# Feed-forward matmuls as two interleaved 64-row halves, weighted sums in runs of 16, in a fused attention and feed-forward layer

**Profiler page.** How to read it: one execution, slowest core, us unless ns; L and a number is a source line. 1 busy time by engine, 2 the same in 40 slices (tenths; PEclk the granted TensorE clock), 3 DMA queues, 4 the chain that set the end, 5 groups by cost and what they waited for, 6 DMA issues and landing times.

```text
span 3255.4 us, 43127 instructions; the slowest of 8 cores (3174.0 to 3255.4 us)
## 1 busy us (share of the span) xinstructions
PE 2835.4 (87%) x13722; PEld 1170.9 (36%) x13722; DVE 1447.4 (44%) x2588; ACT 1586.8 (49%) x2429; POOL 382.9 (12%) x689
## 2 busy tenths in 40 slices
PE   1976889999999996999789999799799799998769
PEld 0432334444444442333233333233333233333324
DVE  3554434431000003666555656456456466665532
ACT  2443322221111124777557776477576577766510
POOL 0000111110000000001220001220002210012200
PEclk9998999999999998999899999899899899999879
DMA  9845653695545539768996669996769996769994
GB/s 212 225 140 147 137 121 94 120 159 113 104 91 116 108 91 117 142 131 187 192 211 146 153 133 185 194 210 131 123 154 205 203 193 138 147 147 226 206 178 149
DMA packets 716269, 502.88 MB, mean 154 GB/s; under 512 B 613713, under 2 KB 650834, under 8 KB 700114
## 3 DMA queue, kind: packets, MB, share of 16 engines
q0 software_dynamic: 62048, 273.26, 38.7%
q1 hardware_dynamic: 654002, 226.86, 37.9%
HBM read 367.97 MB, written 119.54 MB: 150 GB/s over the span
## 4 chain that ended last, share of the span: by engine, by line
PE 55%; DMA 19%; DVE 11%; issue 5%; SPq 5%; ACT 3%; POOL 1%; DVEq 1%; ACTq 0%; POOLq 0%
PE ps L401 13%; PE ps L362 13%; DMA facc<-stg 9%; PE ps L461 7%; PE ps L445 6%; PE ps L344 5%; PE ps L345 5%; PE ps L391 4%; DVE e L706 3%; SPq L972 3%; PE ps L422 2%; DMA xt<-xin 2%; DMA at<-e 2%; DVE st L597 2%; SPq L948 2%
## 5 line engine op out<-in xcount | busy, mean ns | idle before, releaser
L552 ACT ACTIVATE e<-ps,bias_sb 128x1024 bf16<-128x1024 f32 x1024 | 1140.3, 1114 | 612.5 <-PE ps L447 559.0
L401 PE MATMUL ps<-xb,gu 128*128 128x512 bf16 x2816 | 741.0, 388 | 10.6 <-DMA gu<-gu 9.4
L706 DVE SCALAR_TENSOR_TENSOR e<-e,cc,e 128x1024 bf16<-128x1024 bf16 x512 | 634.9, 1280 | 14.2 <-DVE cc L701 1.2
L344 PE MATMUL ps<-xb,wk 128*128 128x512 bf16 x1280 | 501.3, 392 | 79.0 <-DMA xb<-xnat 66.7
L345 PE MATMUL ps<-xb,wk 128*128 128x512 bf16 x1280 | 500.4, 391 | 0.0
L362 PE MATMUL ps<-wv,xb 128*128 128x512 bf16 x2048 | 444.0, 380 | 0.0
L461 PE MATMUL ps<-at,vb 128*128 128x256 bf16 x2048 | 327.2, 285 | 109.2 <-DMA at<-e 58.9
L391 PE MATMUL ps<-hb,dn 128*128 128x512 bf16 x1408 | 390.2, 402 | 36.8 <-DMA dn<-dn 33.1
L445 PE MATMUL ps<-kb,qd 64*128 64x512 bf16 x1024 | 407.5, 398 | 14.7 <-ACT e L552 14.6
L447 PE MATMUL ps<-kb,qd 64*128 64x512 bf16 x1024 | 407.8, 398 | 0.0
L401 PEld LDWEIGHTS ps<-xb,gu 128*128 128x128 bf16 x2816 | 252.6, 99 | 278.9 <-issue 96.8
(11 more groups left out here) (96 smaller groups left out, 1688.0 us busy)
## 6 DMA issues: line engine op xcount, KB each, us to landing
gu_c<-gu POOLq DMA_DIRECT2D x34, 1024.0 KB, 9.0
gu<-gu_c POOLq DMA_DIRECT2D x34, 1024.0 KB, 7.0
xt<-xin SPq DMA_DIRECT2D x32, 1024.0 KB, 6.2
facc<-stg POOLq DMA_DIRECT2D x128, 256.0 KB, 7.2
stg<-facc POOLq DMA_DIRECT2D x96, 256.0 KB, 5.9
dn<-dn POOLq DMA_DIRECT2D x64, 352.0 KB, 6.8
wk<-wkq POOLq DMA_DIRECT2D x16, 1024.0 KB, 17.5
k_s<-eo POOLq DMA_DIRECT2D x64, 256.0 KB, 4.3
```

What stands on the lines that cost most here:

```text
L344: t.matmul(ps[:, b0, :], wkb[w % 4][:, k, 0:128], xk, start=k == 0, stop=k == 15)
L401: m = t.matmul(bank, gub[c % 2][:, s, k, :], xb[0][:, k, qh * 512:qh * 512 + 512], start=k == 0, stop=k == 15)
L552: s.activation(dst, ps[:, b0:b0 + 2, :], AF.Exp, bias=bias_sb[:, bc:bc + 1], scale=0.125, accum_out=dcol[:, tau % 8, n % 8:n % 8 + 1]).the ...
L706: v.scalar_tensor_tensor(e1p, e2b[:, (4 * tau + i) % 6, :], cc[:], e1p, ALU.mult, ALU.add).then_inc(s_comb, 1)
```

**Starting point.**

| what | value |
|---|---|
| time, median of 3 | 3247.77 us (3226.79 to 3259.9) |
| the profiled execution | 3257.03 us, span 3255.4 us |
| spans of the cores | 3174.0 to 3255.4 us, mean granted clock 0.948 to 0.959 |
| PE busy | 2835.4 us (87%) |
| ACT busy | 1586.8 us (49%), 1140.3 of it in L552 (1114 ns each) and 198.9 in its accumulator reads (194 ns each) |
| DVE busy | 1447.4 us (44%) |
| DMA | 502.88 MB, mean 154 GB/s |
| L344 idle before | 79.0 us, 66.7 of it for xb<-xnat |
| 128x256 matmuls of L461 | 2048, 285 ns mean |
| from about 1240 us | the slots of attention and feed-forward |

**Reference program.**

```
xn = layernorm(x)                            # x: 2 x 4096 x 2048, f32
q, k, v = xn @ Wq.T, xn @ Wk.T, xn @ Wv.T    # 16 heads, each with two q/k parts of 64
q, k = rope(q), rope(k)
p1, p2 = softmax(q1 @ k1.T / 8), softmax(q2 @ k2.T / 8)
attn = p1 @ v - lam * (p2 @ v)
attn = attn * rsqrt(mean(attn**2) + 1e-5) * gamma * (1 - LAMBDA_INIT)
g = (xn @ gate_w.T) * gate_s                 # 5632 wide
u = (xn @ up_w.T) * up_s
ffn = ((silu(g) * u) @ down_w.T) * down_s
out = x + attn @ Wo.T + ffn
```

**Patch.**

- Each feed-forward matmul of 128 rows is split into two of 64 rows, at the two row positions of the array. PE issues, per step, the lower half of job n and the upper half of job n-1, which go to different PSUM banks; the two halves of one job follow each other by one job.
- The weighted sum of a pair is issued as 2 runs of 16 matmuls, in slots 0 and 3 of 16, and those slots have no feed-forward steps. The links of the root-mean-square chain are moved to other slots (PE 56 to 52 and 61 to 58, DVE 54 to 51, 57 to 52 and 62 to 60, counted in a cycle of 32).
- In the first stage the loads of x are issued by GpSimd ahead of time rather than by SyncE between the transposes; a tile is normalized after a job's own work rather than ahead of it; statistics run one tile further ahead; the first weight loads come in another order.
- The down weights are cast to bf16 into `dn_c` during the value projections and loaded from there; 16 rather than 34 gate and up blocks are cast beforehand.

```diff
-LOOK = 2
-PRE = 10
+PRE = 28
...
 def pv_of_slot(n):
-    if n < 30 or (n - 30) // 16 >= NPAIR or (n - 30) % 16 >= 8:
+    if n < 30 or (n - 30) // 16 >= NPAIR or (n - 30) % 16 not in (0, 3):
         return None
-    return (n - 30) // 16, (n - 30) % 16
...
-JEND = np.cumsum(JSTEPS)
+NJOB = len(JOBS)
+PSTEPS = [max(JSTEPS[n] if n < NJOB else 0, JSTEPS[n - 1] if n > 0 else 0) for n in range(NJOB + 1)]
+PEND = np.cumsum(PSTEPS)
+JEND = PEND[1:] + 1
 TOTAL_STEPS = int(JEND[-1])
 
 
 def step_plan():
     pv = sum(1 for n in range(FEND) if pv_of_slot(n) is not None)
-    f = (TOTAL_STEPS + 2.0 * pv) / FEND
+    f = TOTAL_STEPS / (FEND - pv)
     cum, acc = [], 0.0
     for n in range(FEND):
-        acc += f - (2.0 if pv_of_slot(n) is not None else 0.0)
+        acc += f if pv_of_slot(n) is None else 0.0
...
-XSLOT = [(i % 5 if i < 20 else i % 2) for i in range(NT)]
+XSLOT = [i % 5 for i in range(25)] + [0, 1, 3, 0, 1, 0, 1]
+TILES_AT = [[4], [5], [6, 7]] + [[n + 5] if n + 5 < NT else [] for n in range(3, NJ)]
...
+    dn_c = nc.dram_tensor("dn_c", [16, 128, 5632], BF16, kind="Internal").ap()
...
-    xt = [at(f"xt{i}", [128, E], F32, (Y0 + i * 8 * KB) if i < 2 else X0 + 64 * KB + (i - 2) * 8 * KB)
-          for i in range(5)]
+    xt = [at(f"xt{i}", [128, E], F32, off) for i, off in enumerate(
+        (Y0, Y0 + 8 * KB, X0 + 64 * KB, X0 + 80 * KB, X0 + 88 * KB))]
...
+        def ffn_half(j, k, lo):
+            kind, g, i, qh = JOBS[j]
+            bank = ps[:, 4 + j % 3, :]
+            rows = slice(lo, lo + 64)
+            if kind == "down":
+                w = dnb[(g * 16 + i) % 3][rows, k, :]
+                x = hb[rows, k, qh * 512:qh * 512 + 512]
+            else:
+                w = gub[(g * GCH + i) % 2][rows, 0 if kind == "gate" else 1, k, :]
+                x = xb[qh][rows, k, :]
+            return t.matmul(bank, w, x, start=lo == 0 and k == 0, stop=lo == 64 and k == JSTEPS[j] - 1,
+                            tile_position=(lo, 0))
+
         def ffn():
-            for j, (kind, g, i, qh) in enumerate(JOBS):
-                bank = ps[:, 4 + j % 3, :]
-                if j >= 3:
-                    t.wait_ge(s_free, j - 2)
-                else:
-                    t.wait_ge(s_vc, NV)
-                    t.wait_ge(s_max, NJ)
-                if kind == "down":
-                    d = g * 16 + i
-                    t.wait_ge(dn_in[d % 3], 16 * (d // 3 + 1))
-                    for k in range(GCH):
-                        if k == GCH - 1:
-                            t.wait_ge(s_free, LAST_GATE[g] + 1)
-                        elif k == 0:
-                            t.wait_ge(s_free, LAST_GATE[g] - 1)
-                        m = t.matmul(bank, dnb[d % 3][:, k, :], hb[:, k, qh * 512:qh * 512 + 512],
-                                     start=k == 0, stop=k == GCH - 1)
-                        if k == GCH - 1:
-                            m.then_inc(s_ffn, 1)
-                        yield
-                else:
-                    c = g * GCH + i
-                    t.wait_ge(gu_in[c % 2], 16 * (c // 2 + 1))
-                    s = 0 if kind == "gate" else 1
-                    for k in range(16):
-                        m = t.matmul(bank, gub[c % 2][:, s, k, :], xb[0][:, k, qh * 512:qh * 512 + 512],
-                                     start=k == 0, stop=k == 15)
-                        if k == 15:
-                            m.then_inc(s_ffn, 1)
-                        yield
+            behind = None
+
+            def upper(j, k):
+                if k == 0:
+                    t.wait_ge(s_half, j + 1)
+                m = ffn_half(j, k, 64)
+                if k == JSTEPS[j] - 1:
+                    m.then_inc(s_ffn, 1)
+
+            for n in range(NJOB + 1):
+                if n < NJOB:
+                    kind, g, i, qh = JOBS[n]
+                    if n >= 3:
+                        t.wait_ge(s_free, n - 2)
+                    else:
+                        t.wait_ge(s_vc, NV)
+                        t.wait_ge(s_max, NJ)
+                    if kind == "down":
+                        d = g * 16 + i
+                        t.wait_ge(dn_in[d % 3], 16 * (d // 3 + 1))
+                        t.wait_ge(s_free, LAST_GATE[g] - 1)
+                    else:
+                        c = g * GCH + i
+                        t.wait_ge(gu_in[c % 2], 16 * (c // 2 + 1))
+                for k in range(PSTEPS[n]):
+                    if n < NJOB and k < JSTEPS[n]:
+                        if JOBS[n][0] == "down" and JOBS[n][3] == 1 and k == GCH - 1:
+                            t.wait_ge(s_free, LAST_GATE[JOBS[n][1]] + 1)
+                        m = ffn_half(n, k, 0)
+                        if k == JSTEPS[n] - 1:
+                            m.then_inc(s_half, 1)
+                    if behind is not None:
+                        upper(*behind)
+                    behind = (n - 1, k) if n > 0 and k < JSTEPS[n - 1] else None
+                    yield
+            upper(*behind)
+            yield
...
-                for b in range(part * 4, part * 4 + 4):
+                for b in range(part * 16, part * 16 + 16):
                     m = t.matmul(ps[:, 7, (p % 2) * 256:(p % 2) * 256 + 256], vb[h % 2][:, b, :],
                                  atb[p % 2][:, b, :], start=b == 0, stop=b == 31)
-                if part == 7:
+                if part == 1:
                     m.then_inc(s_pv, 1)
-            if n >= 56 and (n - 56) % 32 == 0 and (n - 56) // 32 < NG:
-                G = (n - 56) // 32
+            if n >= 52 and (n - 52) % 32 == 0 and (n - 52) // 32 < NG:
+                G = (n - 52) // 32
                 t.wait_ge(s_sqa, G + 1)
                 for q in range(4):
                     m = t.matmul(ps[:, 7, q:q + 1], sqa[:, q * 128:q * 128 + 128], ones128[:, 0:1],
                                  start=True, stop=True)
                 m.then_inc(s_ms, 1)
-            if n >= 61 and (n - 61) % 32 == 0 and (n - 61) // 32 < NG:
-                G = (n - 61) // 32
+            if n >= 58 and (n - 58) % 32 == 0 and (n - 58) // 32 < NG:
+                G = (n - 58) // 32
...
-        for i in range(4 + LOOK):
-            ln(i)
+        for i in range(4):
+            tile(i)
         for n in range(NJ):
-            ln(n + 4 + LOOK)
             s.wait_ge(s_k, n + 1)
...
+            for i in TILES_AT[n]:
+                tile(i)
...
-            if n >= 54 and (n - 54) % 32 == 0 and (n - 54) // 32 < NG:
-                G = (n - 54) // 32
+            if n >= 51 and (n - 51) % 32 == 0 and (n - 51) // 32 < NG:
+                G = (n - 51) // 32
...
-            if n >= 57 and (n - 57) % 32 == 0 and (n - 57) // 32 < NG:
-                G = (n - 57) // 32
+            if n >= 52 and (n - 52) % 32 == 0 and (n - 52) // 32 < NG:
+                G = (n - 52) // 32
...
-            if n >= 62 and (n - 62) % 32 == 0 and (n - 62) // 32 < NG:
-                G = (n - 62) // 32
+            if n >= 60 and (n - 60) % 32 == 0 and (n - 60) // 32 < NG:
+                G = (n - 60) // 32
...
+        def tile(i):
+            if i + 1 < NT:
+                rstd(i + 1)
+            if i + 2 < NT:
+                stats(i + 2)
...
+        def xload(i):
+            if XPREV[i] >= 0:
+                g.wait_ge(s_nat, XPREV[i] + 1)
+            g.dma_start(out=xt[XSLOT[i]][:], in_=xin[i]).then_inc(x_in[XSLOT[i]], 16)
+
+        def wload(w):
+            g.dma_start(out=wkb[w % 4][:].rearrange("p k c -> p (k c)"), in_=wkq[w]).then_inc(w_in[w % 4], 16)
+
+        for i in range(4):
+            xload(i)
+        wload(0)
+        wload(1)
+        g.dma_start(out=blkb[:], in_=blk).then_inc(c2_in, 16)
+        g.dma_start(out=identb[:], in_=idn).then_inc(c2_in, 16)
+        g.dma_start(out=tab[0][:].rearrange("p a t -> p (a t)"), in_=rot[0]).then_inc(tab_in[0], 16)
+        xload(4)
+        wload(2)
+        for i in range(5, 7):
+            xload(i)
+        wload(3)
+        for i in range(7, NT):
+            if XJOB[i] == 0:
+                xload(i)
+        g.dma_start(out=tab[1][:].rearrange("p a t -> p (a t)"), in_=rot[1]).then_inc(tab_in[1], 16)
+
+        def precast_dn(oc):
+            g.dma_start(out=dn_c[oc], in_=dn[oc]).then_inc(pred[oc % 4], 16)
...
+            for i in range(NT):
+                if XJOB[i] == n and n > 0:
+                    xload(i)
...
+                if ndn < 16:
+                    precast_dn(ndn)
+                    ndn += 1
...
-                            in_=dn[oc][:, gg * GCH * 128:(gg + 1) * GCH * 128]).then_inc(dn_in[d % 3], 16)
+                            in_=dn_c[oc][:, gg * GCH * 128:(gg + 1) * GCH * 128]).then_inc(dn_in[d % 3], 16)
...
-            y.dma_start_transpose(out=xb[i // 8][:, :, (i % 8) * 128:(i % 8) * 128 + 128],
+            y.dma_start_transpose(out=xb[i // 4][:, :, (i % 4) * 128:(i % 4) * 128 + 128],
                                   in_=xnat[i % 2][:]).then_inc(x_tr[i % 4], 16)
```

(59 more changed lines are left out.)

**Outcome.** The kernel now needs 4.1% less time.

The changed kernel takes 3112.51 us (median of 3, 3109.43 to 3166.72) against 3247.77 us: a ratio of 0.9588, 95% interval 0.947 to 0.9705. The ratios, and the times of the variants, rest on executions in which neither die ran slower at a lower granted clock than the other; the variant with 128-row feed-forward matmuls and the one with bf16 down weights alone left one such execution each, so they have a time and no ratio.

A forecast was written before the change was run, and what follows sets the result against it. PE was taken to set the pace in the slots, busy 1640 of 1880 us. Turns (194 us) and moved chain (80), less 85, gave 190 us; the first stage 40: 3248 - 190 - 40 = 3018 us, range 2900 to 3170.

The forecast's parts named there:

- The saved turns: Attention and feed-forward slots: 14 of 16 lose the 0.22 us turn between 64-row and 128-row work, 194 us of work.
- the forecast's strongest way to the other side: Feed-forward halves: a pair takes 0.295 us, not 0.215, costing 340 us more, total about 3340; slower by over 1%: 0.12.
- The moved chain: Slots: moving the root-mean-square chain gives back most of 61.1 + 50.4 us of PE waits, say 80 us.
- ScalarE's floor: Slots: ScalarE needs 1.114 + 0.194 us plus the tanh, about 1.36, above PE's 1.25 us without weighted sums.
- taking off 85 us: Slots: deduction from the 274 us of turns and chain, for ScalarE's time and DMA-limited down stages, leaving 190 us gained.
- down stages that move little: Down stages, some 590 of 1880 us: DMA is at 1.16 of its share, so they will move little.
- The first part: First stage: gains 40 us from x loads no longer queuing between transposes and fewer weights ahead of the first tiles.

**Why the prediction was right on the side and wrong in its terms.**

The forecast was 3018 us, in a range of 2900 to 3170; 3112.51 was measured, a gain of 135 us where 230 were expected. The direction and the range held. The causes were only partly those that the forecast named.

**The main cause.** Two things made the kernel faster, in different stages. In the down stages it was the bf16 down weights: with the f32 loads put back, and nothing else undone, the down stages went from 634 to 718 us and the ratio to the kernel before was 0.998 (0.992 to 1.004). Added alone to the kernel before they shortened the down stages from 679 to 619 us. In the gate and up stages it was fewer turns between 64-row and 128-row matmuls: with 128-row feed-forward matmuls put back these stages went from 1055 to 1128 us, while the down stages became 20 us shorter. Halves alone made no difference to the whole (ratio 0.999, 0.994 to 1.003), and the runs of 16 alone made the kernel 1.2% slower. Halves and runs of 16 are needed together for 14 of 16 slots to lose the turn: the work of PE in the slots (their time without its waits and without what the clock costs) fell from 1547 to 1409 us with both, to 1469 with halves alone, and not at all with the runs alone (1542).

**The saved turns: mechanism right, size wrong.** The forecast took 0.22 us per turn and back, 194 us of work, and a pair of halves in 0.215 us. The trace shows 0.216 us per pair and a quiet slot of 1.30 us against 1.51; the rate of 0.295 us, the forecast's strongest way to the other side, did not occur. Sixteen slots without waits take 21.92 us in the changed kernel and 24.6 to 24.8 before, or with 128-row matmuls and runs of 16; over 1008 slots that is about 180 us. But putting the 128-row matmuls back cost only 53 us. The slots come apart as follows (median core, us; waits are PE's idle gaps of over 0.15 us, "lost to the clock" is half of the time at a granted clock of 1.2 rather than 2.4 GHz):

| | slots | PE waits | lost to the clock | rest |
|---|---|---|---|---|
| before | 1842 | 202 | 95 | 1547 |
| changed, 128 rows | 1737 | 127 | 54 | 1559 |
| changed | 1684 | 199 | 78 | 1409 |

So the halves save 150 us of work, three quarters of the term, and give back 72 us in waits and 24 at the lower clock. What the rows name of the waits (median core): the eviction of the down jobs, `stg`, 43 us against 1, the down weights, 22 against 10, and the evictions of gate and up jobs, `hb` and `ts`, 10 against none. The forecast had no term for any of them. With halves a job stays in its PSUM bank while the next one runs, so one of three banks less is free for eviction; that this is why `stg` is waited for fits the program, and the wait came also when the halves were added alone (from 1 to 59 us), but a fourth bank was not tried. The Trainium skill, TensorEngine Tiling (Array Packing), Restrictions and Gotchas, says that row tiling raises the pressure on PSUM, as different row tiles write to different banks; the wait for `stg` fits that. The time at the lower clock is longest in the kernels in which PE waits longest (54 us lost with 127 us of waits, 73 with 161, 78 to 112 with 199 to 228, 113 with 267); why stays open.

**The down stages: a term that was missing.** The forecast saw DMA at 1.16 of its share there and concluded that these stages would move little. It gave the bf16 down weights no term, although they halve what these loads read. This was the largest single part: 84 us when taken out, 60 when added alone. The median core waited 22 us for these loads in the kernel before, and 73 us in the changed kernel with f32 weights, against 22 in the changed kernel itself.

**The moved chain: 80 us forecast, 26 to 46 measured.** With its links back in the old slots the slots took 1715 us against 1689, and over three executions each the median core took 3114 us against 3068. The forecast took the waits of two links (61.1 and 50.4 us) as removable by the move. The waits for the whole chain did fall, from 131 to 75 us, but the halves alone already bring them to 77, and in the changed kernel the move is worth only 12 (87 against 75); the larger part of its gain is time at the lower clock, 110 against 78 us lost. The 75 us that remain have another name: PE now waits for the link in front, `sqa`, because VectorE first finishes four combines of up to 1.28 us.

**ScalarE's floor was wrong.** The forecast added 1.114 and 0.194 us and the tanh to 1.36 us per slot and held that against the gain. When ScalarE has work waiting, exponentials start 1760.97 - 1759.88 = 1.09 us apart, so most of the accumulator read overlaps the next exponential. The timeline of ScalarE in the changed kernel:

```profile
1759.88 1.11 ACT L578 ACTIVATE e<-ps,bias_sb 128x1024 bf16<-128x1024 f32 x1
1760.88 0.21 ACT L578 ACTIVATION_READ_ACCUMULATOR e<-ps,bias_sb 128x1 f32 x1
1760.97 1.12 ACT L578 ACTIVATE e<-ps,bias_sb 128x1024 bf16<-128x1024 f32 x1
```

PE waited only 9 us for exponentials. So this reason for taking off 85 us isn't there, and the other one, down stages that move little, fell with the bf16 weights. That nearly as much, 96 us of the halves' gain, was lost to other waits and to the clock is a coincidence.

**The first part: the wrong sign.** 40 us of gain were forecast, from x loads that no longer queue between the transposes and from fewer weights ahead of the first tiles, and 15 were lost. Moving the x loads to GpSimd was the loss: the transposes then took 9 to 12 us instead of 4, and PE's waits for them went from 65 to 150 us. With the loads back on SyncE between the transposes, and all else of the change kept, this part took 697 us, 65 less than in the changed kernel and 50 less than before. Those 50 us are not what the forecast named either: the longest wait for the transposed x, ahead of the first job, where fewer weights should tell, is 67 to 76 us in the changed kernel and 61 to 65 with the loads on SyncE, against 62 to 67 before, while PE's waits for the row maximum `kmax` fell from 60 to 4 us. That goes with the new order, a tile normalized after a job's own work, which was not tried alone. Normalizing each tile a job earlier changed nothing (763 us against 762).

**The sum.** Taken out one at a time: halves 53, bf16 weights 84, chain 26, and the first part -15, together 148 us, against 145 between the median cores of the two profiles. The agreement proves little, as the parts depend on one another: the weights are worth 84 us with the halves and 60 without, the chain 12 us of waits with the halves and some 80 without (155 us against 71 in kernels with 128-row matmuls that also differ in the down weights and the first part). The runs of 16 were taken alone only (about -20). That the time fell within the range is in part luck: the slots were to gain 190 us from turns and chain, and gained some 150 only with the bf16 weights, for which there was no term.

**What to carry to other kernels.**

Price every line of a change in the stage where it acts, also the one that looks like housekeeping: a cast moved out of a DMA-bound stage was worth more here than the rebuilt matmuls. A faster PE slot gives back what its neighbours need in microseconds, not in slots: check evictions, bank slack and the program order of the engine that feeds the next link. Before moving loads to a queue of their own, look at what runs in the meantime: transposes that shared a queue with them landed in 4 to 5 us rather than 9 to 12. And take a gain apart into work, waits and clock before adding it to others: two parts of a change can take off the same wait.

**What the runs showed of the hardware that was not expected.**

- Two 64-row matmuls of 512 columns at the two row positions sustain one pair per 0.216 us over runs of ten, weight loads included; a turn to 128-row work and back costs about 0.21 us (1.51 against 1.30 us for a slot).
- A transpose of 128x2048 bf16 from SBUF to SBUF lands in 3.7 to 3.8 us (median) in the kernel before and in 5.0 to 5.5 in the changed one when the f32 loads stand in the same queue, and in 9 to 15 us when they are issued from GpSimd's queue; those loads themselves took 9 to 17 instead of 6 to 7 us.
- The accumulator read of 0.19 us behind an exponential costs the next one almost nothing: starts are 1.09 us apart with 1.11 us each.
- Of the slots' time, what is left without PE's waits and without half of the time at 1.2 GHz hardly varies: 1542 to 1559 us in the four kernels with 128-row feed-forward matmuls, though their waits run from 127 to 222 us and what they lose to the clock from 54 to 96. Kernels whose PE waited more stood longer at 1.2 GHz.
